# A transformer layer on eight cores: other sums for the seven products, attention spread between gate and up products, and V with tokens as rows

### What does this kernel compute?

```python
xn = layernorm(x)                                   # x: 2 x 8192 x 2048, no gain or bias
q, k, v = xn @ Wq.T, xn @ Wk.T, xn @ Wv.T           # 16 heads of 128
q, k = apply_rope(q), apply_rope(k)                 # the same rotation for all heads of a token
q = q.reshape(B, S, 4, 4, 128).transpose(0, 1, 3, 2, 4).reshape(B, S, 16, 128)
scores = einsum('bshd,bstd->bsht', q, k) / sqrt(128)   # between the 16 heads of ONE token
attn = einsum('bsht,bstd->bshd', softmax(scores), v).reshape(B, S, 2048)
# _qlinear: (wq - 128) * scale[:, None], wq int32 in 0..255; hidden size 5632
ffn = _qlinear(silu(_qlinear(xn, wq_gate, s_gate)) * _qlinear(xn, wq_up, s_up), wq_down, s_down)
out = x + attn @ Wo.T + ffn
```

### What was edited?

- The seven products of a unit use another set of sums (a Winograd form). Weights: S1 = c2 + c3, S2 = S1 - c0, c2 - c0, S4 = c1 - S2, four blocks in place of five, made for each unit by three VectorE ops. Results: five VectorE combinations in place of six and one ScalarE copy in place of three. A unit now uses three PSUM banks, in two sets; the two banks left belong to attention and the transposes.
- The seven products of one unit are interleaved with those of the next: on TensorE the order of a period is m7(w), m1(u), m2(w), m6(u), m4(w), m5(u), m3(w), with u the unit of the period and w the one before.
- The sequence of a chunk is v, k, q, then eight pairs of gate and up units, and so on; Wo comes behind the first down units. Attention has no stage of its own: 43 batches of three groups are done in the slots between the products of the first eight gate (scores) and up (times V) units, up to six a unit.
- V is computed with tokens as rows (x is the stationary operand), stored to DRAM and read back in the groups' order, with a 129th column of ones that gives the sums of the exponentials. The scores come out transposed already, so no transposes of V or of the probabilities are left, and the mask is a minimum on VectorE. One VectorE tensor_tensor divides a batch by its sums. The result goes to DRAM and comes back through four DMA transposes.
- The int8 weights are centred (minus 128) as four blocks on ScalarE for each unit, where it had been two.
- The layer norm of the second chunk is done between the first chunk's gate, up and down units; it goes to DRAM and comes back through four DMA transposes. In the first chunk, the v units begin when two of the eight token tiles are there.
- The residual x is copied to y inside DRAM, and the rest is added to it by accumulating DMAs.

```diff
--- before.py
+++ after.py
...
+        for kind in ("v", "k", "q"):
+            for op in range(8):
+                unit(kind, c, op)
+        for j in range(8):
+            unit("gate", c, 0, 0, j)
+            unit("up", c, 0, 0, j)
+        unit("gate", c, 0, 1, 0)
         for op in range(8):
-            un = unit("wo", c, 8)
-            un.op = op
-        for g in range(3):
-            for j in range(GP[g]):
-                for kind in ("gate", "up"):
-                    un = unit(kind, c, 8)
-                    un.g, un.j, un.ct = g, j, ct
-                    ct += 1
-            for op in range(8):
-                un = unit("fz" if g == 2 else "fa", c, GP[g])
-                un.g, un.op, un.ct = g, op, ct
-                ct += 1
+            unit("fa", c, op, 0)
+        unit("up", c, 0, 1, 0)
+        unit("gate", c, 0, 1, 1)
+        unit("up", c, 0, 1, 1)
+        for op in range(8):
+            unit("wo", c, op)
+        for j in range(2, 7):
+            unit("gate", c, 0, 1, j)
+            unit("up", c, 0, 1, j)
+        unit("gate", c, 0, 2, 0)
+        for op in range(8):
+            unit("fa", c, op, 1)
+        unit("up", c, 0, 2, 0)
+        for j in range(1, 7):
+            unit("gate", c, 0, 2, j)
+            unit("up", c, 0, 2, j)
+        for op in range(8):
+            unit("fz", c, op, 2)
...
+        def turn_attention(c, tb, k, name):
+            o = AOFF[name] * 512
+            e.dma_start_transpose(view(AO, o, [[512, 8], [1, 512]]),
+                                  at_d[c, tb * 512:(tb + 1) * 512, k * 1024:(k + 1) * 1024]).then_inc(s_at[2 * tb + k], 16)
...
+        def load_vt(c, b):
+            t = NB * c + b
+            n = len(groups(b))
+            g = 3 * b
+            src = v_d[c].rearrange("(g i) (h d) -> (i h) g d", i=8, d=128)[:, g:g + n, :]
+            e.dma_start(view(VT, t % 4 * 480, [[160, n], [1, 128]]), src).then_inc(s_vt[t % 4], 16)
+        def store_o(c, b):
+            t = NB * c + b
+            n = len(groups(b))
+            g = 3 * b
+            e.wait_ge(v_o, t + 1)
+            dst = at_d[c].rearrange("(g i) (h d) -> (i h) g d", i=8, d=128)[:, g:g + n, :]
+            e.dma_start(dst, OB[t % 3][:, 0:n * 128].rearrange("p (g d) -> p g d", d=128)).then_inc(s_o[t % 3], 16)
...
+        def m7(un):
+            e.wait_ge(v_u2, un.u + 1)
+            if un.kind == "v":
+                e.wait_ge(v_w3, 2 * (set_of(un) + 1))
+            product(un, 7, BB[un.u % 2], False).then_inc(p_m7, 1)
+        def m2(un):
+            e.wait_ge(a_snap, un.u + 1)
+            if un.kind == "v":
+                e.wait_ge(s_vw[un.op // 4][1], 16 * (un.c + 1))
+            else:
+                wait_c1(e, un)
+            product(un, 2, BA[un.u % 2], False).then_inc(p_m2, 1)
+        def m4(un):
+            e.wait_ge(v_u3, un.u + 1)
+            product(un, 4, BB[un.u % 2], False).then_inc(p_m4, 1)
+        def m3(un):
+            e.wait_ge(v_c22, un.u + 1)
+            if un.kind == "v":
+                e.wait_ge(v_w4, 2 * (set_of(un) + 1))
+            else:
+                e.wait_ge(v_s4, un.r + 1)
+            product(un, 3, BD[un.u % 2], False).then_inc(p_m3, 1)
...
+        def scores(c, b):
+            t = NB * c + b
+            if b == 0:
+                last = the("q", c, 7)
+                e.wait_ge(a_q, 24 * (c + 1))
+                e.wait_ge(v_c12, last.u + 1)
+                if c == 0:
+                    e.wait_ge(a_scl, 3)
+                else:
+                    e.wait_ge(a_y, 16 * c)
+            if t > 0:
+                e.wait_ge(a_exp, t)
+            for k, g in enumerate(groups(b)):
+                ins = e.matmul(PE_[:, k * 128:(k + 1) * 128], Kb[:, g * 128:(g + 1) * 128],
+                               Qb[:, g * 128:(g + 1) * 128], start=True, stop=True, skip_group_check=True)
+            ins.then_inc(p_sc, 1)
+        def times_v(c, b):
+            t = NB * c + b
+            e.wait_ge(v_pm, t + 1)
+            e.wait_ge(s_vt[t % 4], 16 * (t // 4 + 1))
+            if t > 0:
+                e.wait_ge(v_o, t)
+            for k, g in enumerate(groups(b)):
+                ins = e.matmul(PF_[:, k * 129:(k + 1) * 129], PB[t % 6][:, k * 128:(k + 1) * 128],
+                               VT[:, t % 4 * 480 + k * 160:t % 4 * 480 + k * 160 + 129],
+                               start=True, stop=True, skip_group_check=True)
+            ins.then_inc(p_av, 1)
...
+            between(p, 0)
             if w is not None:
-                wait_b(w)
-            if un.ct >= 0:
-                e.wait_ge(a_ct, un.ct + 1)
-                product(un, BB, centered, 0, SB, True, True)
-                if w is not None:
-                    wait_c(w)
-                product(un, BC, centered, 1, SA, True, True)
+                m7(w)
+            between(p, 1)
+            if u is not None:
+                m1(u)
+            between(p, 2)
+            if w is not None:
+                m2(w)
+            between(p, 3)
+            if u is not None:
+                m6(u)
+            between(p, 4)
+            if w is not None:
+                m4(w)
+            between(p, 5)
+            if u is not None:
+                m5(u)
+            if w is not None:
...
+        def s23(un):
+            n = un.nj * 128
+            wait_c0(e, un)
+            e.wait_ge(v_s1, un.r + 1)
+            if un.prev is not None:
+                e.wait_ge(p_m6, un.prev.u + 1)
+            a = c_off(un, 2)
+            e.tensor_tensor(view(WR, a, [[s_off(un, 1) - a, 2], [1, n]]), view(WR, a, [[s_off(un, 0) - a, 2], [1, n]]),
+                            view(WR, c_off(un, 0), [[0, 2], [1, n]]), ALU.subtract).then_inc(v_s23, 1)
...
+        def act_sums(un):
+            def off(name):
+                return act_off(un.g, un.j, name)
+            e.wait_ge(v_b, 4 * un.i + 4)
+            e.tensor_tensor(view(ACTP, off(T1), [[off(T3) - off(T1), 2], [1, 512]]), view(ACTP, off(T3), [[0, 2], [1, 512]]),
+                            view(ACTP, off(B11), [[off(B22) - off(B11), 2], [1, 512]]), ALU.subtract).then_inc(v_t, 1)
+            e.wait_ge(v_t, 3 * un.i + 1)
+            e.tensor_tensor(act_tile(un, T2), act_tile(un, B22), act_tile(un, T1), ALU.subtract).then_inc(v_t, 1)
+            e.wait_ge(v_t, 3 * un.i + 2)
+            e.tensor_tensor(act_tile(un, T4), act_tile(un, B21), act_tile(un, T2), ALU.subtract).then_inc(v_t, 1)
...
+        def get_u2(un):
+            s = un.u % 2
+            e.wait_ge(p_m6, un.u + 1)
+            e.wait_ge(a_snap, un.u + 1)
+            e.tensor_tensor(U2S[s][:], M1S[s][:], BB[s][:], ALU.add).then_inc(v_u2, 1)
+        def get_u3(un):
+            s = un.u % 2
+            e.wait_ge(p_m7, un.u + 1)
+            e.tensor_tensor(U3S[:], M1S[s][:], BB[s][:], ALU.add).then_inc(v_u3, 1)
+        def get_c22(un):
+            e.wait_ge(p_m5, un.u + 1)
+            e.wait_ge(v_u3, un.u + 1)
+            take(un, 3, U3S[:], BD[un.u % 2][:])
+        def get_c21(un):
+            e.wait_ge(p_m4, un.u + 1)
+            take(un, 2, M1S[un.u % 2][:], BB[un.u % 2][:])
+        def get_c12(un):
+            e.wait_ge(p_m3, un.u + 1)
+            e.wait_ge(v_u2, un.u + 1)
+            take(un, 1, U2S[un.u % 2][:], BD[un.u % 2][:])
+        def attention(p, slot):
+            av = batch(AVP, p, slot)
+            if av is not None:
+                c, b = av
+                t = NB * c + b
+                n = len(groups(b))
+                e.wait_ge(p_av, t + 1)
+                if t >= 3:
+                    e.wait_ge(s_o[t % 3], 16 * (t // 3))
+                r = t % 3 * 3
+                e.reciprocal(ri[:, r:r + n], view(PF_, 128, [[129, n]])).then_inc(v_ri, 1)
+                e.wait_ge(v_ri, t + 1)
+                e.tensor_tensor(OB[t % 3][:, 0:n * 128].rearrange("p (g d) -> p g d", d=128), view(PF_, 0, [[129, n], [1, 128]]),
+                                view(ri, r, [[1, n], [0, 128]]), ALU.mult).then_inc(v_o, 1)
+            qk = batch(QKP, p, slot)
+            if qk is not None:
+                c, b = qk
+                t = NB * c + b
+                n = len(groups(b)) * 128
+                if t == 0:
+                    e.wait_ge(s_msk, 16)
+                e.wait_ge(a_exp, t + 1)
+                e.tensor_tensor(PB[t % 6][:, 0:n], PB[t % 6][:, 0:n], MT[:, 0:n], ALU.min).then_inc(v_pm, 1)
...
```

More of the change, by code:

```diff
@@ L20 @@
 NCH = 2
-NGRP = CH // 8
-NBAT = NGRP // 4
-PERM = [(h % 4) * 4 + h // 4 for h in range(NH)]
+NB = 43
+PERM = [(h % 4) * 4 + h // 4 for h in range(16)]
 RSQ = 0.08838834764831845
@@ L49, in __init__ @@
         self.i = i
-        self.nj = nj
+        self.nj = 8
+        self.r = -1
         self.ct = -1
-        self.mat = self.pr = self.g = self.j = self.op = 0
+        self.ld = 0
+        self.op = self.g = self.j = 0
+        self.prev = self.prevcb = None
 def schedule():
     units = []
[L57 to L62, removed]
+    count = {}
+    ring = []
@@ new lines, in schedule, with unit @@
```

(266 more changed lines are left out.)

1529 lines of the change are left out of this document (722 added, 807 removed).

### What did one profiled run look like?

The page is one execution under the profiler, slowest core; times in us unless marked ns, Lnnn a source line. Parts: engine busy times, 40 slices in busy tenths (PEclk is TensorE's granted clock), DMA queues, the critical chain, the costliest instruction groups (busy, mean ns, idle before and its releaser), DMA issues.

```text
span 2856.5 us, 38796 instructions; the slowest of 8 cores (2842.9 to 2856.5 us)
## 1 busy us (share of the span) xinstructions
PE 2607.4 (91%) x12579; PEld 1222.1 (43%) x12579; DVE 1873.8 (66%) x2596; ACT 1076.3 (38%) x1465; POOL 103.8 (4%) x178
## 2 busy tenths in 40 slices
PE   2999997999999999999718999979999999999997
PEld 1444454444444444444313444544444444444443
DVE  5555566577656766777745555675677567667777
ACT  3222264244354445442132222542443544354421
POOL 0000000000010001000000000000000100010000
PEclk9999966999999999999958999669999999999999
DMA  5222201422174237325862222014222642273257
GB/s 149 74 89 89 74 31 60 177 104 89 60 174 129 83 81 175 126 87 178 255 143 70 83 87 87 31 60 158 110 87 74 155 140 89 80 178 126 87 188 242
DMA packets 74497, 325.59 MB, mean 114 GB/s; under 512 B 5625, under 2 KB 38448, under 8 KB 42560
## 3 DMA queue, kind: packets, MB, share of 16 engines
q0 software_dynamic: 24384, 172.11, 20.3%
q1 hardware_dynamic: 48640, 142.62, 15.2%
q10 hardware_dynamic: 1280, 8.39, 1.3%
HBM read 186.78 MB, written 67.11 MB: 89 GB/s over the span
## 4 chain that ended last, share of the span: by engine, by line
PE 85%; DVE 6%; DMA 4%; issue 3%; ACT 2%; SPq 0%; DVEq 0%; ACTq 0%; POOL 0%; POOLq 0%
PE p L500 41%; PE pb L500 39%; DMA st<-scr 2%; PE pb L612 1%; PE p L643 1%; PE pb L649 1%; PE p L624 1%; DVE bn L800 1%; PE p L641 1%; ACT xn_b L1032 1%; DMA raw<-wq 1%; DVE asum L859 1%; DMA xbuf<-x 1%; DVE xres L785 0%; DVE xres L783 0%
## 5 line engine op out<-in xcount | busy, mean ns | idle before, releaser
L500 PE MATMUL pb<-X,wdf 128*128 128x512 bf16 x2720 | 598.5, 379 | 1.1 <-ACT snap L950 1.0
L500 PE MATMUL p<-X,wdf 128*128 128x512 bf16 x2720 | 598.2, 379 | 0.0
L913 ACT ACTIVATE wc<-raw,zp_t 128x2048 bf16<-128x2048 bf16 (+1 forms) x136 | 264.6, 1946 | 372.3 <-PE pb L500 319.2
L500 PEld LDWEIGHTS pb<-X,wdf 128*128 128x128 bf16 x2720 | 266.0, 98 | 322.5 <-issue 2.1
L500 PEld LDWEIGHTS p<-X,wdf 128*128 128x128 bf16 x2720 | 266.1, 98 | 320.9 <-issue 0.2
L679 DVE TENSOR_TENSOR wdf<-raw 128x3072 bf16<-128x3072 bf16 (+1 forms) x200 | 344.2, 1721 | 37.5 <-DMA raw<-wd 20.6
L681 DVE TENSOR_TENSOR wdf<-raw 128x2048 bf16<-128x2048 bf16 (+1 forms) x200 | 239.6, 1198 | 0.0
L691 DVE TENSOR_TENSOR snap<-snap,snap 128x512 f32<-128x512 f32 x200 | 138.2, 691 | 142.2 <-ACT snap L954 142.2
L694 DVE TENSOR_TENSOR snap<-snap,snap 128x512 f32<-128x512 f32 x200 | 138.5, 693 | 128.9 <-ACT snap L958 122.1
L500 PE MATMUL pb<-act,wdf 128*128 128x512 bf16 x880 | 199.4, 383 | 15.0 <-DVE xres L783 13.0
L500 PE MATMUL p<-act,wdf 128*128 128x512 bf16 x880 | 195.6, 379 | 13.2 <-DVE xres L783 8.5
(11 more groups left out here) (157 smaller groups left out, 2930.2 us busy)
## 6 DMA issues: line engine op xcount, KB each, us to landing
raw<-wg POOLq DMA_DIRECT2D x44, 1024.0 KB, 5.3
raw<-wu POOLq DMA_DIRECT2D x44, 1024.0 KB, 5.1
scr<-st POOLq DMA_DIRECT2D x32, 1024.0 KB, 8.7
raw<-wd POOLq DMA_DIRECT2D x32, 896.0 KB, 7.6
raw<-wq SPq DMA_DIRECT2D x16, 1024.0 KB, 5.8
raw<-wk SPq DMA_DIRECT2D x16, 1024.0 KB, 5.3
raw<-wv SPq DMA_DIRECT2D x16, 1024.0 KB, 5.3
raw<-wo SPq DMA_DIRECT2D x16, 1024.0 KB, 5.6
```

What stands on the lines that cost most here:

```text
L500: ins = e.matmul(bank[un.u % 2], weights(un, k, j), operand(un, name, j), start=(first and j == 0), stop=(j == un.nj - 1), skip_group_chec ...
L913: e.activation(view(WC[u % 2], 0, [[n, 2], [1, n]]), view(RAW["ef"][u % 2], 0, [[3 * n, 2], [1, n]]), AF.Identity, bias=zp_t[:]).then_inc( ...
```

### How long did it take before?

| what | value |
|---|---|
| median of three runs | 2866.6 us (2863.34 to 2871.39) |
| span of the profiled execution, slowest of 8 cores | 2856.5 us |
| spans of the eight cores | 2842.9 to 2856.5 us |
| PE (TensorE) busy | 2607.4 us, 91% of the span |
| DVE (VectorE) busy | 1873.8 us, 66% |
| ACT (ScalarE) busy | 1076.3 us, 38% |
| POOL busy | 103.8 us, 4% |
| HBM read, written | 186.78 MB, 67.11 MB |

### What was predicted before the run?

TensorE was taken to bound the kernel: 2366 us of products + 50 first head + 77 bursts + 50 division waits + 25 down stages + 25 transposes and chunk boundary + 30 end = 2623 us; predicted 2625 us, 2540 to 2740.

### Did it help?

The edit cost 3.8% of the run time.

The kernel became slower: 2973.62 and 2975.68 us against 2863.34 to 2871.39 us before, a ratio of 1.0376, 95% interval 1.0349 to 1.0403.

A forecast was written before the change was run, and what follows sets the result against it.

The forecast's parts named there:

- 25 for the down stages: Down stages: 25 us allowed for late operands, a guess and not a row.
- 30 for the end: End of the kernel: 30 us allowed, a guess and not a row.
- The 2366 us for products: TensorE, whole kernel: 10976 product matmuls at 0.2156 us each cost 2366 us, their number unchanged.
- Attention's stage goes, and 77 us of bursts come: Attention: 204 us of stage removed; 172 bursts of three matmuls added, about 0.45 us each, weight loads hardly hidden, 77 us.
- the 50 us allowed for waits: Up units' start: five us of older VectorE work ahead of the division freeing the attention bank; 50 us guessed.
- VectorE "has room": Pair of gate and up units: VectorE's work makes some 23 us against 29 of TensorE.
- The first head: Start of the first chunk: some 82 us lost before should become about 50.
- The chunk boundary: Second chunk's head: 89 us lost before goes; 25 us guessed for DMA transposes and the boundary.
- The strongest way to the other side: Attention bursts: single scores bank, small-packet DMAs cost some 2 us each of 172; transposes delay weight loads; 2900 us, slower 0.05.

### Why was the prediction wrong?

Forecast were 2625 us (2540 to 2740) and an almost certain gain; measured were 2974 and 2976, a loss of 3.8%. The forecast was a sum: 2366 us for the 10976 product matmuls, 50 for the first head, 77 for the small matmuls of attention (172 bursts of three), 50 for waits on the division, 25 for the down stages, 25 for the chunk boundary, 30 for the end. Beyond the products it had 257 us, and the trace has 606. Of the 349 us that it was short, 178 lie in the two attention stretches, 63 in the k units, 39 in the head, 22 at the chunk boundary, 9 at the end and 38 in the other stages.

**The main cause of the measured outcome** is the order in which VectorE and ScalarE do the attention's small ops. TensorE reuses one PSUM bank for the scores and one for the product with V, so each burst waits until the other engine has read the burst before. In VectorE's program the 0.84 us division (with its reciprocal) stood behind 4.9 us of weight sums, activation sums and an older unit's result, which could wait, and in ScalarE's the exponential stood behind a copy whose input TensorE makes only later. TensorE stood still for 120 us over the division and 63 over the exponential, and ran long parts of the stretch at 1.2 GHz: granted clock 0.88 in 344 us. With VectorE's order alone mended the kernel took 2836 to 2851 us instead of 2974; with ScalarE's alone, 2926 to 2942; with both, and the copies paced, 2716 to 2724, where the kernel before takes 2859 to 2866.

**The 2366 us for products (0.2156 us for each of 10976 matmuls): right.** The changed kernel's q units do 446 matmuls in 96 us, 0.215 us each, and the count was the same.

**"Attention's stage goes, and 77 us of bursts come": the sign of the balance was wrong, though the bursts were overestimated.** The stage's 204 us did go. An undisturbed burst costs far less than the 0.45 us forecast: three scores bursts follow one another at 600.09, 601.98 and 603.88 us with eight product matmuls (1.72 us) between, so each adds about 0.17 us, some 30 us for all 172; as they ran, many at half clock, they took 19 us in each chunk. Most of the time of the weight loads is hidden after all.

**The step that failed is the 50 us allowed for waits.** The mechanism was named (five us of older work ahead of the division, with the bank held), and then priced by a guess. The trace of the change shows 4.9 us of older ops and a stall of 4.7 us in twelve up units, 57 us already, and another of 2.4 us later in each. The exponential had no term at all, and what a stall does to the clock had none either. Together: the two attention stretches took 305 us beyond their products in place of the 127 forecast (77 + 50). In the first chunk, 151 us are 94 of waits, 19 of bursts and 38 of product matmuls at half rate (186 of 896). With both orders mended and the copies paced these became 25, 18 and 10 us (48 matmuls), at a clock of 0.97.

**VectorE "has room": right, and misleading.** It was busy for 172 of 344 us. Room on average says nothing about who stands ahead in an in-order queue.

**The first head, forecast at about 50 us, cost 89:** 26 to the first product, 17.7 of them for the first normalized rows, and 62 between the first v units, which begin with two of eight token tiles and then wait for the rest (13.7 us at one time for the sums of x, 6.7 for a result of VectorE), at a clock of 0.88. It did no better than the 80 us before. This was looked at in the trace only.

**The chunk boundary, forecast to lose 25 us where 89 had been lost, went roughly as said.** 121 us beyond products in and behind the last down units became 47: 74 us gained where 64 were forecast, and 22 more left than forecast. The DMA transposes landed fast, 10.1 and 9.3 us for 1 MB. The Trainium skill, "Advanced Engine Details and Errata", section "X-Bar Transpose (TRN2)", says that they are as fast as ordinary DMAs on this chip; the trace agrees for the time to landing, with 11.1 us for the plain 1 MB loads of the weights of V beside the 9.3. But the transposes were not harmless, since each holds its queue much longer than a plain load: four took 22.3 us of the SP queue, where two plain 1 MB loads took 1.0 us. The down weights queued behind them came late, and TensorE stood for 10.5 us. In front of the Wo units two transposes held the queue for 12.0 us; VectorE waited 4.0 us for one and then did 4.9 us of sums of attention's result and 3.0 us of older work ahead of the weight sums, and TensorE stood for 7.7 us (in the second chunk 2.3 and 6.0). No run tested this by an edit.

**Not foreseen at all: 63 us in the k units.** Six copies of 1 MB from DRAM to DRAM were issued within 2.9 us in front of a 512 KB weight load, which then took 26 us, and TensorE stood for 28.4 us in the first chunk and 29.5 in the second. With the copies paced, and nothing else changed, the kernel took 2922 to 2931 us, 48 us less.

**The strongest way to the other side** was put as 2 us of waiting at each of 172 bursts, from the single bank and the small DMAs, and transposes in front of weight loads. The single bank was right: 183 us of waits at 172 bursts are 1.1 us each. The small DMAs were not: no wait of TensorE's for a load of V shows. The transposes did hold up a weight load, as it said, but that is one stall of 10.5 us and a part of two more, of 7.7 and 6.0, where the loss was 108 us. A chance of 0.05 for slower was far too small for a forecast whose own text named this wait and could not price it.

Open: how the head could be shortened, and what the stalls behind the DMA transposes would give back.

### What carries over to other kernels?

When work is put into slots between the matmuls of other work, price it slot by slot: write down each helper engine's program order beside TensorE's, and add up what stands ahead of the op that frees the bank. Average busy shares do not show it, and behind the longer stalls TensorE also ran for a while at half clock (2.6 us lost behind one of 4.7 us). Put the short op that TensorE waits for first and the long ones that nobody waits for last, and give background DMAs a pace before they share 16 engines with weight loads. Look at what stands in a DMA queue in front of a weight load too, and at how long each entry holds the queue.

### What did the runs show of the hardware?

- After each of the twelve idle times of 4.7 us TensorE came back at 1.2 GHz: 3.62 us for eight matmuls of 512 columns in place of 1.89. Behind ten of 2.9 us in the same stretches the eight took 3.1 to 3.4 us, and behind most of 1.4, 1.7 and 2.4 us they took 1.89. With the exponential's waits alone cut (62.6 to 25.8 us) the clock of the two attention stretches stayed at 0.87 and 0.89; with the division's alone cut (120.0 to 15.7) it was 0.92 and 0.91, with both 0.97 and 0.98.
- A DMA transpose of 1 MB took 3.9 to 7.5 us of the SP queue to issue (median 6.0 over the eight of attention's result), and four in a row 22.3 us; two plain loads of 1 MB took 1.0 us. The time to landing was alike, 9.3 and 11.1 us.
- VectorE and ScalarE write bf16 at a step of 16 elements much more slowly than in runs of eight. The K and Q results, 128x512, took 0.69 us on VectorE and 0.60 on ScalarE before; with heads innermost they take 2.34 and 2.37. It made VectorE 87% busy in the q units (83.06 of 96 us), with TensorE still never waiting:

```profile
L1072 DVE TENSOR_TENSOR Kb<-u,pd 128x512 bf16<-128x512 f32 x16 | 37.5, 2342 | 10.4 <-PE pd L685 9.5
...
L1315 ACT ACTIVATE Kb<-pa 128x512 bf16<-128x512 f32 x8 | 19.0, 2373 | 8.6 <-PE pa L685 8.6
```

- Exponential and silu in turn cost 22 table loads in one attention stretch of ScalarE, 1283 ns each, 28 us:

```profile
L1353 ACT ACT_TABLE_LOAD x11 | 14.1, 1283 | 4.5 <-PE pe L841 4.3
L1294 ACT ACT_TABLE_LOAD x11 | 14.1, 1283 | 6.4 <-DVE cb L1078 6.2
```

  The Trainium skill, "ScalarE: Activation LUTs", section "What ACT_TABLE_LOAD costs", gives about 1283 ns for the load, and about 1380 ns more for a drain. The trace agrees with the first. Of the second it shows nothing here: an exponential began 1.30 us after its table load did (637.00 and 635.70 us), and the load 0.02 us after the op before it ended.
